# Linear attention of the last layer as a pipeline over pairs, with the head mix read from two shifted copies in 32 partitions

## What was changed

- The layer norm ahead of the stage also transposes its result (`turn="paired"`): batch b goes to partitions 0 to 63 or 64 to 127 of column block b // 2 of `flipped`, and the attention reads it there. The copies to `tile` by GpSimd, the transposes and `x_t` of the stage fall away.
- Keys, values, queries and the rest have two buffers, and TensorE's program is a pipeline: in step c come keys and values of pair c, the turned keys of c-1, the queries of c, the key-query product of c-1, the outputs of c-2 and the head mix of c-4.
- The attended values are stored to DRAM, one transfer a pair, and read back in 4 transfers a pair of 64 rows of 1492 bytes (373 float32) each: two by SyncE, two by ScalarE, whose issues stand behind all its own work of the stage.
- The line buffer is 32 partitions wide and has one buffer for each pair: two copies of the 16 rows, the second shifted by 4 elements. The mix needs 4 matmuls a tile in place of 8.
- GpSimd zeroes the four line buffers ahead of the stores (3080 float32 for each of 32 partitions, four times); the bias is added by VectorE as the result is copied out.

```diff
-        normalise("a3_ln", state, normed, 1e-5)
+        normalise("a3_ln", state, normed, 1e-5, turn="paired")
+        o_rows = nc.dram_tensor("a3_o_rows", (B // 2, 2, 8, 8, T), F32, kind="Internal").ap()
...
+                def turned_to(b):
+                    if turn == "paired":
+                        return flipped[D * (b % 2):D * (b % 2) + D, b // 2, PADL:PADL + TP]
+                    return flipped[0:D, b, PADL:PADL + TP]
...
-            in_line = sb("a3_in_line", [P, 8 * T], F32, ctx)
+            pairs_of, copies, lead = B // 2, 2, 4
+            x_t = flipped[:, :, PADL:PADL + TP]
+            in_line = sb("a3_in_line", [16 * copies, pairs_of, NT * 8 * P + 8], F32, ctx)
...
+            def line(eng, c, s, q):
+                r, at = 16 * q + 8 * s, lead - 4 * q
+                eng.dma_start(in_line[r:r + 8, c, at:at + 8 * T].rearrange("e (h t) -> e h t", h=8), o_rows[c, s].rearrange("h e t -> e h t")).then_inc(lined_up[c], 16)
...
             def _(sp):
-                sp.wait_ge(lined_up, 1)
-                for c in range(0, B // 2):
-                    sp.wait_ge(o_ready.sem, o_ready.at(c))
...
-                    sp.wait_ge(y_sum.sem, y_sum.at(c - 1))
...
-                    for s in range(2):
-                        for h in range(8):
-                            sp.dma_start(in_line[8 * s:8 * s + 8, h * T:(h + 1) * T], o_t[D * s + 8 * h:D * s + 8 * h + 8, :]).then_inc(lined_up, 16)
+                sp.wait_ge(cleared, pairs_of)
+                for c in range(pairs_of):
+                    sp.wait_ge(o_ready, c + 1)
+                    sp.dma_start(o_rows[c].rearrange("s h e t -> (s h e) t"), o_t[:, c % 2, :]).then_inc(o_stored, 16)
+                    sp.wait_ge(o_stored, 16 * (c + 1))
+                    for q in range(copies):
+                        line(sp, c, 0, q)
...
             def _(pool):
...
+                for c in range(pairs_of):
+                    pool.memset(in_line[:, c, :], 0.0).then_inc(cleared, 1)
...
             def _(pe):
...
+                def mix_heads(c):
+                    pe.wait_ge(lined_up[c], 16 * 2 * copies)
+                    if c > 0:
+                        pe.wait_ge(y_read, c)
                     for j in range(NT):
-                        y = y_ps[0:TK[j], j * P:(j + 1) * P]
-                        for g in range(8):
-                            at = 8 * P * j + g
-                            mm = pe.matmul(y, in_line[:, at:at + 8 * (TK[j] - 1) + 1:8], W("a3_out", g * P, (g + 1) * P), start=(g == 0), stop=(g == 7))
-                    mm.then_inc(y_sum.sem, 1)
+                        for g in range(4):
+                            at = 8 * P * j + g + lead
+                            mm = pe.matmul(y_ps[:, j * P:(j + 1) * P], in_line[:, c, at:at + 8 * (P - 1) + 1:8], W("a3_out", g * P, (g + 1) * P), start=(g == 0), stop=(g == 3))
+                    mm.then_inc(y_sum, 1)
...
+                for c in range(pairs_of + 4):
+                    if c < pairs_of:
+                        keys(c)
+                        values(c)
+                    if 1 <= c <= pairs_of:
+                        turn_keys(c - 1)
+                    if c < pairs_of:
+                        queries(c)
+                    if 1 <= c <= pairs_of:
+                        key_query(c - 1)
+                    if 2 <= c <= pairs_of + 1:
+                        outputs(c - 2)
+                    if 4 <= c:
+                        mix_heads(c - 4)
...
             def _(act):
...
+                act.activation(table_primer[:, :], ident[:, 0:1], ACT.Exp)
+                for c in range(pairs_of + 1):
+                    if c < pairs_of:
+                        exponentials(c)
+                    if c > 0:
+                        keep_keys(c - 1)
+                    if c < pairs_of:
+                        keep_queries(c)
+                act.wait_ge(cleared, pairs_of)
+                for c in range(pairs_of):
+                    act.wait_ge(o_stored, 16 * (c + 1))
+                    for q in range(copies):
+                        line(act, c, 1, q)
...
-                chain.link(dve.memset(in_line[0:D, :], 0.0))
-                chain.link(dve.memset(in_line[D:P, :], 1.0))
...
+                def keep_mixed(c):
+                    dve.wait_ge(y_sum, c + 1)
                     y = y_ps[:, 0:NT * P].rearrange("p (j s d) -> p s j d", s=2, d=D)
                     for s in range(2):
-                        dve.tensor_copy(pairs(normed)[:, c, s, 0:2, :], y[:, s, 0:2, :])
-                        ins = dve.tensor_copy(pairs(normed)[0:LAST, c, s, 2, :], y[0:LAST, s, 2, :])
-                    ins.then_inc(y_read.sem, 1)
+                        ins = dve.tensor_tensor(normed[:, 2 * c + s, :, :], y[:, s, :, :], R("a3_bout").unsqueeze(1).broadcast_to([P, NT, D]), ALU.add)
+                    ins.then_inc(y_read, 1)
```

More of the change, by code:

```diff
@@ new lines, in tower @@
+            pairs_of, copies, lead = B // 2, 2, 4
+            x_t = flipped[:, :, PADL:PADL + TP]
+            k_exp = sb("a3_k_exp", [P, 2, TP], F32, ctx)
+            v_t = sb("a3_v", [P, 2, T], F32, ctx)
+            q_tok = sb("a3_q_tok", [P, 2, NT, P], F32, ctx)
+            k_tok = sb("a3_k_tok", [P, 2, NT, P], F32, ctx)
+            mass = sb("a3_mass", [P, pairs_of, 4], F32, ctx)
+            pair = sb("a3_pair", [P, 2, P], F32, ctx)
+            o_t = sb("a3_o", [P, 2, T], F32, ctx)
+            in_line = sb("a3_in_line", [16 * copies, pairs_of, NT * 8 * P + 8], F32, ctx)
@@ new lines, in tower, with semaphore @@
+            k_ps = ctx.enter_context(nc.psum_tensor("a3_k_ps", [P, 2, 512], F32))
+            v_ps, q_ps, kt_ps, pair_ps, o_ps, y_ps = (ctx.enter_context(nc.psum_tensor(f"a3_{n}_ps", [P, 512], F32)) for n in ("v", "q", "kt", "pair", "o", "y"))
+            def semaphore(n):
+                return ctx.enter_context(nc.semaphore(f"a3_{n}"))
+            k_sum, top, exped, kt_sum, kt_ready = semaphore("k_sum"), semaphore("top"), semaphore("exped"), semaphore("kt_sum"), semaphore("kt_ready")
+            v_sum, v_ready, q_sum, q_ready = semaphore("v_sum"), semaphore("v_ready"), semaphore("q_sum"), semaphore("q_ready")
@@ L2267, in tower @@
+            pair_sum, pair_ready, inverse = semaphore("pair_sum"), semaphore("pair_ready"), semaphore("inverse")
+            o_sum, o_ready, o_stored = semaphore("o_sum"), semaphore("o_ready"), semaphore("o_stored")
+            lined_up = [semaphore(f"lined_up{c}") for c in range(pairs_of)]
+            y_sum, y_read, padded, cleared = semaphore("y_sum"), semaphore("y_read"), semaphore("padded"), semaphore("cleared")
             block = ctx.enter_context(nc.Block())
+            def line(eng, c, s, q):
+                r, at = 16 * q + 8 * s, lead - 4 * q
+                eng.dma_start(in_line[r:r + 8, c, at:at + 8 * T].rearrange("e (h t) -> e h t", h=8), o_rows[c, s].rearrange("h e t -> e h t")).then_inc(lined_up[c], 16)
@@ L2284, in _ @@
[L2284 to L2288, removed]
+                for c in range(pairs_of):
+                    pool.memset(in_line[:, c, :], 0.0).then_inc(cleared, 1)
             @block.tensor
             def _(pe):
-                for x in (x_sum, k_sum, v_sum, q_sum, kt_sum, pair_sum, o_sum, y_sum):
-                    pe.sem_inc(x.sem, x.buffers)
@@ L2305, in attend @@
-                def attend(c, follows):
-                    pe.wait_ge(staged.sem, staged.at(c))
-                    pe.wait_ge(x_ready.sem, x_ready.at(c - 1))
-                    for j in range(NT):
[L2309 to L2316, removed]
-                    for j in range(NT):
[L2318 to L2321, removed]
-                    for j in range(NT):
[L2323 to L2341, removed]
+                def keys(c):
+                    if c > 1:
+                        pe.wait_ge(exped, c - 1)
+                    pe.matmul(k_ps[:, c % 2, 0:T], W("a3_qkv", P, 2 * P), x_t[:, c, 0:T], start=True, stop=True).then_inc(k_sum, 1)
+                def values(c):
+                    if c > 0:
+                        pe.wait_ge(v_ready, c)
+                    pe.matmul(v_ps[:, 0:T], W("a3_qkv", 2 * P, 3 * P), x_t[:, c, 0:T], start=True, stop=True).then_inc(v_sum, 1)
@@ new lines, in queries, with turn_keys @@
+                def queries(c):
+                    if c > 0:
+                        pe.wait_ge(q_ready, c)
+                    for j in range(NT):
+                        mm = pe.matmul(q_ps[:, j * P:(j + 1) * P], x_t[:, c, j * P:(j + 1) * P], W("a3_qkv", 0, P), start=True, stop=True)
+                    mm.then_inc(q_sum, 1)
+                def turn_keys(c):
+                    pe.wait_ge(padded, 1)
+                    pe.wait_ge(exped, c + 1)
+                    if c > 0:
+                        pe.wait_ge(kt_ready, c)
+                    for j in range(NT):
+                        mm = pe.transpose(kt_ps[:, j * P:(j + 1) * P], k_exp[:, c % 2, j * P:(j + 1) * P], ident)
+                    mm.then_inc(kt_sum, 1)
```

(117 more changed lines are left out.)

16 lines of the change are left out of this document (6 added, 10 removed).

## The computation

```python
# h: (8, 373, 64), float32; x is h after a layer norm without gain
def _L3_attn_ref(x, Wqkv, Wout, bout, gamma, beta):
    HEADS, DH = 8, 8
    b, n, c = x.shape
    qkv = (x @ Wqkv).reshape(b, n, 3, HEADS, DH).transpose(2, 0, 3, 1, 4)
    q, k, v = (qkv[0], qkv[1], qkv[2])
    k = jax.nn.softmax(k, axis=-2)          # over the 373 positions
    q = q * SCALE
    A = jnp.einsum('bhid,bhie->bhde', k, q)
    out = jnp.einsum('bhjd,bhde->bhje', v, A)
    out = out.reshape(b, n, c)              # head, position, 8 -> position, 64 without a transpose
    out = out @ Wout + bout
    mu, var = jnp.mean(out, axis=-1, keepdims=True), jnp.var(out, axis=-1, keepdims=True)
    return (out - mu) * jax.lax.rsqrt(var + LN_EPS) * gamma + beta
```

## The kernel as it stood

| | us |
|---|---|
| median of 3 runs | 2225.8 (2224.08 to 2226.31) |
| the profiled execution, its own time | 2225.01 |
| its span | 2223.2 |
| stretch 2017 to 2040 (one pair of the linear attention), TensorE busy | 15.83 of 23.00 |
| the same stretch, VectorE busy | 3.38 |
| the same stretch, ScalarE busy | 1.64 |
| the same stretch, granted clock | 0.85 |
| transfers into the line buffer in the whole stage | 64 of 11.7 KB |

### One profiled run, no edit

One profiled execution on the slowest core, in us unless ns is written; L12 is line 12 of the kernel. 1 busy time (PEld: TensorE's weight loads), 2 busy tenths in 40 slices (PEclk: granted clock), 3 DMA queues, 4 the chain that ended last, 5 costly groups with the idle time before them and its releaser, 6 DMA issues. The chain is left out here.

```text
span 2223.2 us, 31002 instructions
## 1 busy us (share of the span) xinstructions
PE 1737.3 (78%) x11174; PEld 1189.5 (54%) x11174; DVE 1345.4 (61%) x2245; ACT 1142.1 (51%) x2432; POOL 705.5 (32%) x553
## 2 busy tenths in 40 slices
PE   3869999794999984585999999922599996956388
PEld 1446666553666653353777777721244554745366
DVE  5389888727988988744554455366666665241432
ACT  3689878657987862132334443311466664420133
POOL 0057766503876760000000000100265662320014
PEclk9969999996999996696999999855799997978679
DMA  3013222100322321000000000000000000000000
GB/s 124 7 42 97 90 77 83 56 6 28 97 85 80 90 67 75 0 1 0 1 2 1 1 2 1 1 0 1 0 1 1 1 1 1 1 2 9 3 1 14
DMA packets 24410, 64.15 MB, mean 29 GB/s; under 512 B 5957, under 2 KB 7237, under 8 KB 23621
## 3 DMA queue, kind: packets, MB, share of 16 engines
q1 hardware_dynamic: 24261, 62.19, 9.0%
HBM read 59.88 MB, written 1.53 MB: 28 GB/s over the span
## 5 line engine op out<-in xcount | busy, mean ns | idle before, releaser
L825 DVE TENSOR_TENSOR_SCAN hidden<-keep,add_ps 128x746 f32<-128x746 f32 x256 | 429.9, 1699 | 45.4 <-PE add_ps L708 35.8
L789 ACT ACTIVATE keep<-steps,decay 128x744 f32<-128x744 f32 x256 | 232.5, 909 | 68.2 <-DVE hidden L825 64.8
L865 POOL TENSOR_TENSOR flipped<-hidden,c_all 128x746 f32<-128x746 f32 x126 | 205.8, 1638 | 72.3 <-DVE hidden L825 64.8
L1539 DVE TENSOR_REDUCE f_tops<-f_s_ps 128x1 f32<-128x256 f32 (+2 forms) x384 | 135.0, 413 | 139.2 <-PE f_s_ps L1373 139.0
L1510 ACT ACTIVATE f_probs<-f_r_ps 128x746 f32<-128x746 f32 (+2 forms) x192 | 109.4, 580 | 191.8 <-PE f_r_ps L1432 191.8
L1877 POOL TENSOR_SCALAR a_probs<-a_probs,a_inverse 128x373 f32<-128x373 f32 (+1 forms) x128 | 161.3, 1273 | 109.9 <-DVE a_inverse L2036 109.9
L778 ACT ACTIVATE scaled<-drive,b_turned 128x256 f32<-128x256 f32 (+1 forms) x384 | 189.4, 493 | 10.2 <-PE add_ps L708 9.6
L708 PEld LDWEIGHTS add_ps<-early_weights,scaled 128*128 128x128 f32 (+1 forms) x1152 | 146.2, 147 | 83.1 <-issue 52.7
L734 PE MATMUL y_ps<-flipped,early_weights 128*128 128x512 f32 (+3 forms) x512 | 186.7, 490 | 3.7 <-POOL flipped L865 1.5
L708 PE MATMUL add_ps<-early_weights,scaled 128*128 128x128 f32 (+1 forms) x1152 | 172.6, 279 | 20.4 <-DVE add_ps L814 13.5
L780 ACT ACTIVATE scaled<-drive,b_turned 128x128 f32<-128x128 f32 (+1 forms) x384 | 148.3, 386 | 0.0
(11 more groups left out here) (391 smaller groups left out, 3622.0 us busy)
## 6 DMA issues: line engine op xcount, KB each, us to landing
c_all<-bc_rows SPq DMA_DIRECT2D x128, 373.0 KB, 3.4
late_weights<-w SPq DMA_DIRECT2D x1, 4026.5 KB, 13.8
early_weights<-w SPq DMA_DIRECT2D x1, 2165.5 KB, 18.0
rows<-r SPq DMA_DIRECT2D x1, 1624.0 KB, 11.8
x_sb<-x SPq DMA_DIRECT2D x1, 1544.0 KB, 6.5
sel_f<-sel SPq DMA_DIRECT2D x1, 1024.0 KB, 13.5
a_in_line<-a_o SPq DMA_DIRECT2D x64, 11.7 KB
bc_rows<-low SPq DMA_DIRECT2D x16, 46.6 KB, 1.5
```

Source lines behind the costliest of these rows:

```text
L789: act.activation(both(keep[h])[:, :, 1:T], of_pair(steps, h, c)[:, :, 1:T], ACT.Exp, scale=decay[:, 1, h * NS + n:h * NS + n + 1]).then_in ...
L825: dve.tensor_tensor_scan(hidden[h], keep[h], add_ps[:, h, first:first + wide], 0.0, ALU.mult, ALU.add).then_inc(hidden_ready, 1)
L865: pool.tensor_tensor(seen[u % 8], hidden[h], c_all[g % 2], ALU.mult).then_inc(seen_ready, 1)
L1539: dve.tensor_reduce(tops[g][0:m, qt, col:col + 1], s_ps[0:m, slot(k), 0:w], AX.X, ALU.max, negate=True).then_inc(s_drained, 1)
```

## Expected

One serial loop bounds the stage: mixes 23.5 us apart, 11.4 matmuls plus 12.1 transfer wait. First mix near 2007 plus four mixes of 26.5 ends at 2033.5, not 2090.2: 56 us less, 2170 us, between 2160 and 2186.

## On the chip

The edit saved 2.6% of the run time.

The changed kernel takes 2167.5 us (median of 4 runs, 2166.6 to 2168.8) against 2225.2 us (4 runs, 2224.1 to 2226.3): a ratio of 0.9742, 95% interval 0.9728 to 0.9755. That is 57.7 us less.

What follows compares the result with a forecast made beforehand.

Steps and rivals of the forecast that it cites:

- the end of the stage: Linear attention stage, up to the next layer norm: forecast to end at 2033.5 us instead of 2090.2, 56 us less.
- The norm takes on the transposes and keys start 4 us earlier: Layer norm ahead of the stage: transposes add 3.5 us there, first key matmul near 1982.5 instead of 1986.5.
- From first keys to kept outputs 14 us, as three pairs interleave: First pair's attention: 14 us when interleaved with two other pairs, 8.4 us before; outputs near 1996.5.
- GpSimd's clearing takes 20 us, by the rate of its copies, and may hold the first store: Line buffer clearing ahead of the stores: 12,320 elements at 384 per 0.63 us, 20 us, to about 2002.
- ScalarE's reads wait for its last key copy: Pair 0's read-back: ScalarE issues its two reads only near 2003, so the first mix can start near 2007.
- 373 KB land in 3.4 us, so the four reads do too: Read-back of a pair: about the size of a 373 KB transfer that landed in 3.4 us, hidden for later pairs.
- A mix of half the matmuls takes 5.7 us, and 0.9 us to copy out: Head mixes: 5.7 us of matmuls plus 0.9 us copy out each; four take 26.5 us, to 2033.5.
- Slower if the reads are far below that rate: Eight-partition reads: at 27 us a pair the stage ends near 2105, kernel 2241 us; chance of slower 0.02.

## Looking back

### Why the prediction was right

It said 2170 us, between 2160 and 2186; the kernel takes 2167.5. It had the end of the stage go from 2090.2 to 2033.5 us, which is 56.7 us earlier and which it wrote as 56; from norm to norm the stage is 58.4 us shorter. **The main cause of the gain is that the mix of the heads and the lining up of the next pair's heads no longer follow one another, and that each of them is shorter: two mixes were 23.5 us apart (11.4 us of matmuls, 12.1 us of waiting for 16 transfers) and are 7.1 us apart in the mean. These three spacings are 49.0 of the 58.4 us.**

No single part of the change does it, since the spacing is the longest of what overlaps:

- With the changed kernel cut back to a single line buffer, mix and reads alternate again: spacing 12.7 to 13.8 us, 21.1 us lost.
- With one copy of the rows and 8 matmuls a tile instead of 4, the mix is 11.8 us and so is the loop: spacing 12.7 us, 20.2 us lost.
- With 16 small transfers an engine and pair instead of the store and the reads, the issues are the loop: spacing 12.0 us, 23.7 us lost.
- The old kernel with four buffers, and nothing else, gains 20 of the 58 us, at a spacing of 18 us, as the next pair's attention then stands between the mixes on TensorE. In the changed kernel the attention of all pairs but one matmul (the outputs of pair 3) lies ahead of the first mix. The new order wasn't undone alone, so its own worth is read from this run.

Point by point:

- *The norm takes on the transposes and keys start 4 us earlier.* Right: the first key matmul comes 12.7 us after the norm's start instead of 16.3, 3.6 us earlier. The norm itself took 4.3 us more, with 3.5 estimated.
- *From first keys to kept outputs 14 us, as three pairs interleave.* Too long: it took 11.0 us (1984.3 to 1995.3).
- *GpSimd's clearing takes 20 us, by the rate of its copies, and may hold the first store.* This term was twice too long: 3080 elements took 2.655 us, 0.86 ns each, where its copies had taken 1.6 ns. It took 10.5 us and ended with the outputs of pair 0. It held nothing: in the kernel with one buffer to clear, 2.7 us of clearing, the store was issued just as late after the first key matmul, 11.1 us.
- *ScalarE's reads wait for its last key copy.* Right in kind: they were issued at 1998.9, 3.6 us after the outputs were kept instead of the forecast 6.5, as the pipeline ran faster, and only 1.0 us after SyncE's. With all four reads issued by SyncE the first mix wasn't earlier (20.8 us after the first key matmul, against 20.4).
- *373 KB land in 3.4 us, so the four reads do too.* This is the step that failed. The mix started 5.9 us after ScalarE's first read and 6.9 us after SyncE's; with nothing beside them, in the kernel with one line buffer, the last pair's reads took 6.4 us. Nor is it bytes alone: the 3.4 us belong to a transfer of as many bytes. That one writes 128 partitions in rows of 2984 bytes, a read writes 8 partitions in rows of 1492. While the last pair's reads ran, the DMA engines were busy for 0.48 of the time in the mean. The window of that kernel (length, busy us of each engine, granted clock, DMA share, GB/s):

```profile
core 0: us, PE busy (x) PEld busy (x) DVE busy (x) ACT busy (x) POOL busy (x), PEclk, DMA share, GB/s
2041.00:2044.00 3.00, 0.00 (x0) 0.00 (x0) 0.00 (x0) 0.00 (x0) 0.00 (x0) 0.50 0.48 87
```

  The reads have 8 partitions as their outermost dimension on both sides. The Trainium skill, page "DMA: Bandwidth & Descriptors", section "Why a DMA increments its semaphore by 16 and not by 1", says that the number of engines a transfer uses is the largest up to 16 that divides the slowest dimension of both sides, and a dimension of 8 gives 8. The trace fits it: the share was 0.48 over these 3 us (a packet is counted where it starts, and within them single microseconds stand above and below), and in the changed kernel's stage 192 packets were under 512 bytes, which is 8 for each of the 16 reads and 16 for each of the 4 stores, whose sides have 128 rows. How much of the 3 us each of the two differences costs, the 8 partitions and the shorter rows, isn't shown: neither was varied alone, and a form with 16 rows outermost wasn't tried.
- *A mix of half the matmuls takes 5.7 us, and 0.9 us to copy out.* It took 6.1 us, with 0.8 us until the next began, and the second came 7.6 us after the first, as the output matmul of pair 3 (1.6 us recorded) stands between them. The four mixes to the next norm were forecast at 26.5 us and took 28.5.
- *Slower if the reads are far below that rate.* They were slower, but at 6 to 7 us far from the 27 us a pair that this would have taken, and after the first pair they were hidden behind the mixes, with little to spare: for the last pair they were issued 7.5 us before its mix began.

So the mechanism was right, and the closeness of the number is in part luck, as errors of several us cancelled. Counted from the first key matmul the first mix came 4.1 us earlier than forecast (20.4 us, forecast 24.5), in spite of the slower reads, since the attention took 3.0 us less and ScalarE was free sooner. The four mixes took 2.0 us longer, and the first key matmul came 0.4 us later after the norm's start. That makes the 1.7 us by which the stage beat its forecast.

### What to carry to other kernels

When a loop alternates two steps over one buffer, count three prices before giving it more buffers: each step, and whatever the engine's program order will put between them once the wait is gone. What stands on one engine adds up (11.2 us of mix and 6.9 us of attention gave a spacing of 18 us), what stands on different engines and queues overlaps, and the new spacing is the longest of these sums. So one part alone doesn't bring it down: each kernel here that left a part as it was stayed at 11 to 18 us, and only all of them together came to 7. A layout change that needs many small transfers can be cheaper as one store and a few strided reads through memory, even at 2.4 us for the store on the path. Here 16 transfers took 12.1 us a pair, and the reads took 6 to 7 us for twice the bytes. The store and the reads behind it are a loop of their own on the engine that waits for them, 6.5 to 7.2 us a pair here, and that is a fourth price.

### What the runs showed of the hardware

**A busy TensorE that stays at half clock.** In the kernel before, the mix reads 128 partitions of the line buffer, and the clock rose from 0.54 to 1.00 (2.4 GHz) in its course. In the changed kernel it reads 32, and in the kernel with one copy of the rows and 8 matmuls a tile it reads 16. In both the clock stayed at 0.50 (1.2 GHz) with TensorE recorded busy throughout a mix. Windows (length, TensorE busy, granted clock, DMA share, GB/s) of before, of the changed kernel, of the one with one copy, and of the kernel before with four line buffers:

```profile
core 0: us, PE busy (x), PEclk, DMA share, GB/s
2054.24:2060.00 5.76, 5.76 (x24) 0.54 0.00 0
2060.00:2065.60 5.60, 5.60 (x25) 1.00 0.00 0
```

```profile
2012.40:2018.40 6.00, 6.00 (x25) 0.50 0.51 94
```

```profile
2002.30:2014.00 11.70, 11.70 (x48) 0.53 0.20 49
...
2040.90:2052.70 11.80, 11.80 (x48) 0.50 0.00 0
```

```profile
2028.70:2039.70 11.00, 11.00 (x50) 1.00 0.09 17
```

With one copy four mixes, 47 us of matmuls in all, passed at half clock (0.53 in the first, 0.50 in the others). What makes the difference isn't shown: the old buffer has data in 16 partitions, the bias row in one more, and zeros or ones, with weights of zero, in the others, so the number of partitions and their contents changed together. It cost little. A matmul is recorded as two passes, and a pass took 11.0 us / 48 = 0.229 us at 1.00 (the kernel before with four line buffers, second mix) and 11.85 us / 48 = 0.247 us at 0.50 (one copy). A weight load of the mix, which reads every eighth element, takes 331 ns in the changed kernel, at 0.50, and 335 ns in the one before; the turned keys, whose elements lie side by side, load in 140 ns at 1.00. The Trainium skill, page "TensorE: Matmul & The Clock Gate", section "LDWEIGHTS (loading the stationary operand)", says that the load's time goes with the columns and not with the rows, so 32 rows cost what 128 do. The trace agrees on the rows (331 and 335 ns). But 128 columns don't always take the same time here (331 and 140 ns); that the step of eight elements is the reason is likely but wasn't tested by itself. So a mix doesn't get shorter by reading fewer partitions, only by fewer matmuls: 24 passes of 32 partitions took 6.1 us, 48 passes of 16 partitions 11.85 us.

**2.2 us that belong to no part of the stage.** From the norm behind the stage to the end it took 133.0 us in the changed kernel and 135.2 us in the one with a single line buffer, though the code there is the same. The clock rises later in the expert stage there, and fewer matmul passes are done in the same time (36 instead of 54 in the 12 us shown). The same two stretches, 48 to 60 us after that norm, in the changed kernel and in the one with one line buffer:

```profile
2081.20:2087.20 6.00, 4.84 (x15) 0.69 0.00 1
2087.20:2093.20 6.00, 6.00 (x39) 1.00 0.01 3
```

```profile
2100.24:2106.24 6.00, 4.84 (x12) 0.50 0.00 1
2106.24:2112.24 6.00, 6.00 (x24) 0.77 0.01 3
```

Two more of the six kernels that were run beside the changed one had the 135.2 us in their profiled run (heads moved by 32 small transfers, all reads issued by SyncE), and the other three had 132.9 to 133.2 us. Why the clock rises later in some isn't shown. So some 2 us of a difference between two of these kernels can come from there, and the stage itself is better compared in the trace.
